# State tiles of 4 states x 32 channels in a fused Mamba layer, with y by a selection matmul

**Profiler page.** One profiled execution on the slowest core, in us unless ns is written; L12 is line 12 of the kernel. 1 busy time (PEld: TensorE's weight loads), 2 busy tenths in 40 slices (PEclk: granted clock), 3 DMA queues, 4 the chain that ended last, 5 costly groups with the idle time before them and its releaser, 6 DMA issues.

```text
span 4523.7 us, 59645 instructions
## 1 busy us (share of the span) xinstructions
PE 3510.4 (78%) x13264; PEld 1777.1 (39%) x13264; DVE 4337.4 (96%) x5201; ACT 2305.5 (51%) x3566; POOL 3163.8 (70%) x1652
## 2 busy tenths in 40 slices
PE   6677877878777787877878778787787878778787
PEld 2334343334334343343433334343343433434443
DVE  5999999999999999999999999999999999999996
ACT  4455555555555555455555555555555555555441
POOL 2666777677776777777777676777767777777773
PEclk8767989989898998989989899898989989899898
DMA  4102122121211212122121221212112121221211
GB/s 166 56 31 80 51 77 71 45 92 38 88 61 59 87 38 87 54 74 75 43 88 48 78 70 45 92 38 87 61 59 87 38 87 54 73 75 34 79 33 54
DMA packets 145997, 300.55 MB, mean 66 GB/s; under 512 B 16641, under 2 KB 17025, under 8 KB 140322
## 3 DMA queue, kind: packets, MB, share of 16 engines
q1 hardware_dynamic: 145570, 295.86, 19.8%
HBM read 228.16 MB, written 67.63 MB: 65 GB/s over the span
## 4 chain that ended last, share of the span: by engine, by line
DVE 58%; issue 28%; PE 10%; DVEq 2%; ACT 1%; DMA 1%; SPq 0%; POOL 0%; ACTq 0%; POOLq 0%
DVE h L810 26%; DVE acc L829 18%; DVE dtu L871 4%; DVE dtu L889 3%; PE pf L337 3%; PE ht L302 2%; DVEq L99 2%; DVE sz L907 2%; DVE acc L823 2%; PE px L403 1%; PE pb L418 1%; DVE stats L839 1%; DVE acc_f L829 1%; PE pb L374 1%; PE px L418 1%
## 5 line engine op out<-in xcount | busy, mean ns | idle before, releaser
L714 POOL TENSOR_TENSOR dbu<-dtu,b_rep 128x1024 f32<-128x1024 f32 x1024 | 2417.0, 2360 | 1216.3 <-DVE h L810 1208.9
L810 DVE TENSOR_TENSOR_SCAN h<-decay,dbu 128x512 f32<-128x512 f32 x2048 | 2471.8, 1207 | 16.6 <-ACT decay L514 16.5
L514 ACT ACTIVATE decay<-delta,a_sb 128x512 f32 (+1 forms) x2048 | 1415.6, 692 | 2020.2 <-DVE h L810 2010.4
L302 PE MATMUL ht<-ident,h 128*128 128x128 f32 x8192 | 1423.2, 303 | 898.6 <-DVE h L810 454.4
L302 PEld LDWEIGHTS ht<-ident,h 128*128 128x128 f32 x8192 | 1014.6, 153 | 2119.6 <-issue 1104.8
L829 DVE SCALAR_TENSOR_TENSOR acc<-ht,c_now,acc 128x512 f32<-128x512 f32 x1792 | 1301.5, 726 | 22.1 <-PE ht L302 20.6
L374 PE MATMUL pb<-xnt_b,w_zt 128*128 128x512 f32 x960 | 499.9, 624 | 11.1 <-ACT yb L629 7.6
L326 PE MATMUL pf<-xnt,w_xt 128*128 128x512 f32 x992 | 504.2, 612 | 4.9 <-DMA w_xt<-in_w_in 2.0
L418 PE MATMUL pb<-wc_sb,acc_f 128*128 128x512 f32 x512 | 302.0, 680 | 3.7 <-DVE acc_f L928 3.7
L418 PE MATMUL px<-wc_sb,acc_f 128*128 128x512 f32 x512 | 277.7, 630 | 0.0
L871 DVE SCALAR_TENSOR_TENSOR dtu<-pf,cw,dtu 128x511 f32 (+1 forms) x372 | 270.8, 728 | 1.9 <-ACT dtu L544 1.1
(11 more groups left out here) (96 smaller groups left out, 2342.1 us busy)
## 6 DMA issues: line engine op xcount, KB each, us to landing
b_rep<-b_dram SPq DMA_DIRECT2D x256, 256.0 KB, 3.3
w_xt<-in_w_in SPq DMA_DIRECT2D x136, 256.0 KB, 2.8
u_dram<-dtu SPq DMA_DIRECT2D x128, 256.0 KB, 2.0
side<-u_dram SPq DMA_DIRECT2D x128, 256.0 KB, 2.9
w_zt<-in_w_in SPq DMA_DIRECT2D x120, 256.0 KB, 3.1
xn_dram<-xnt SPq DMA_DIRECT2D x16, 1024.0 KB, 6.6
side<-in_x SPq DMA_DIRECT2D x64, 256.0 KB, 2.7
xnt_b<-xn_dram SPq DMA_DIRECT2D x15, 1024.0 KB, 5.7
```

Source lines behind the costliest of these rows:

```text
L302: mm = e.transpose(ht[j % 2][:, i, :], h[s % 2][:, i, j * P:(j + 1) * P], ident[:, :])
L514: e.activation(decay[q % 3][:, :], delta[:, turn(b), tile, :], ACT.Exp, bias=0.0, scale=a_sb[:, n:n + 1]).then_inc(n_decay.sem, 1)
L714: e.tensor_tensor(dbu[q % 2][:, :, :], dtu[:, turn(b), tile:tile + 2, :], b_rep[n % 2][:, None, :].broadcast_to([P, 2, TOK]), ALU.mult).th ...
L810: e.tensor_tensor_scan(h[s % 2][:, i, :], decay[q % 3][:, :], dbu[q // 2 % 2][:, i % 2, :], 0.0, ALU.mult, ALU.add).then_inc(n_scan.sem, 1)
```

**Starting point.**

| what | value |
|---|---|
| time, median of 3 | 4522.36 us |
| the profiled execution's own time | 4525.5 us |
| its span | 4523.7 us |
| DVE busy | 4337.4 us (96%), 5201 instructions |
| PE busy | 3510.4 us (78%), 13264 instructions |
| POOL busy | 3163.8 us (70%), 1652 instructions |
| ACT busy | 2305.5 us (51%), 3566 instructions |
| DMA | 300.55 MB, mean 66 GB/s |
| mean granted clock of TensorE | 0.906 |

**Task.**

```python
xn = _layernorm(x)                                   # x: 16 x 512 tokens x 512
xz = einsum('bld,ed->bel', xn, W_in); x, z = split(xz, 2, axis=1)    # 1024 channels each
x = silu(conv4(x) + conv_b)                          # causal, depthwise: u
dt_r, Bm, Cm = split(einsum('bdl,ed->ble', x, W_x), [32, 48], axis=-1)   # 16 states
delta = softplus(einsum('blr,dr->bdl', dt_r, W_dt) + dt_bias)
def step(state, inp):                                # for each of 512 tokens
    dt_t, u_t, B_t, C_t = inp
    dA = exp(dt_t[:, :, None] * A[None])
    state = state * dA + (dt_t * u_t)[:, :, None] * B_t[:, None, :]
    return state, einsum('bdn,bn->bd', state, C_t)   # y_t
y = (y + D * u) * silu(z)
s = (y @ H) @ W_out.T                                # H: Hadamard matrix
out = x0 + s * silu(xn @ sum(factors) / sqrt(8) + bias)
```

**Patch.** A state tile now has 4 states x 32 channels on its 128 partitions. A step is a group of 4 states for one tile of 128 channels: four scans (one for each 32 channels), again 32 steps in a batch. B and C are read from DRAM with each of their rows spread over 32 partitions, and are then full tiles (`b_rep`, `c_rep`). Delta and dt*u are written to DRAM per tile of 128 channels and read back with each group of 32 channels repeated four times (`delta_rep`, `dtu_rep`; eight reads of 256 KB per channel tile).

C times the state is an elementwise product: VectorE does it for two of the four scanned tiles (which it scans into the one PSUM bank `hp`), GpSimd for the other two in one instruction. TensorE sums over the states by four matmuls with the 128 x 32 matrix `sel`, each into 32 partitions of one bank `yp`, where all four steps of a channel tile add up; a matmul with diag(D) starts that sum with D*u. There are no transposes of the state or of y.

Work that GpSimd did leaves it: the product that makes u, the sum in softplus and the gate by silu(z) are now on VectorE, and the D*u addition is the matmul. The table of times is replaced by fixed places within a period of four steps.

```diff
--- before.py
+++ after.py
 # TensorE
-                n_scan.wait_ge(e, b, HALF * (s + 1))
-                n_mac.wait_ge(e, b, TT * s + j - 1)
-                for i in range(HALF):
-                    mm = e.transpose(ht[j % 2][:, i, :], h[s % 2][:, i, j * P:(j + 1) * P], ident[:, :])
+            def skip(b, k):
+                n_gate.wait_ge(e, b, k)
+                n_su.wait_ge(e, b, k + 1)
+                e.matmul(yp[:, :], diag_d[:, k, :], side_u[:, :], start=True, stop=True).then_inc(n_skip.sem, 1)
+            def state_sum(b, s):
+                n_cmd.wait_ge(e, b, 2 * (s + 1))
+                n_cmp.wait_ge(e, b, s + 1)
+                for r in range(RR):
+                    mm = e.matmul(yp[r * CH:(r + 1) * CH, :], sel[:, :], hc[:, s % 2, r, :],
+                                  start=False, stop=True, tile_position=(0, r * CH), skip_group_check=True)
+                mm.then_inc(n_ysum.sem, 1)
 # GpSimd
+                n_scan.wait_ge(e, b, 2 * m - 6)
+                e.tensor_tensor(dbu[:, m % 4, :, :], dtu_rep[:, i % 2, 2 * p:2 * p + 2, :],
+                                b_rep[:, g:g + 1, :].broadcast_to([P, 2, TOK]), ALU.mult).then_inc(n_dbu.sem, 1)
+            def weigh(b, s):
+                n_scan.wait_ge(e, b, RR * (s + 1))
+                e.tensor_tensor(hc[:, s % 2, 1::2, :], hc[:, s % 2, 1::2, :],
+                                c_rep[:, g:g + 1, :].broadcast_to([P, 2, TOK]), ALU.mult).then_inc(n_cmp.sem, 1)
 # VectorE
-                    op = e.scalar_tensor_tensor(out=to[:, tiles, j, :], in0=ht[j % 2][:, :, :], scalar=c,
-                                                in1=acc[:, tiles, j, :], op0=ALU.mult, op1=ALU.add)
+                if r % 2 == 0:
+                    n_dbu.wait_ge(e, b, q // 2 + 1)
+                    n_cmd.wait_ge(e, b, q // 2)
+                if r == 1:
+                    n_ysum.wait_ge(e, b, s - 1)
+                to = hc[:, s % 2, r, :] if r % 2 else hp[:, :]
+                e.tensor_tensor_scan(to, decay[q % 3][:, :], dbu[:, q // 2 % 4, r % 2, :],
+                                     0.0, ALU.mult, ALU.add).then_inc(n_scan.sem, 1)
+            def weigh(b, s, r):
+                e.tensor_tensor(hc[:, s % 2, r, :], hp[:, :], c_rep[:, g, :], ALU.mult).then_inc(n_cmd.sem, 1)
+            def times_delta(b, i):
+                e.tensor_tensor(dts[:, :], px[:, :], u_sb[:, i, :], ALU.mult).then_inc(n_dtu.sem, 1)
 # the DMA queue
+                for r in range(RR):
+                    src = delta_dram[b, i, r * CH:(r + 1) * CH, :].unsqueeze(0).broadcast_to([NN, CH, TOK])
+                    e.dma_start(delta_rep[:, i % 2, r, :], src).then_inc(n_drep[i % 2].sem, 16)
```

More of the change, by code:

```diff
@@ L22 @@
 TT = TOK // P
[L23 to L26, removed]
 NX = RANK + 2 * NS
 EPS = 1e-5
[L31 to L81, removed]
+NN, CH = 4, 32
+RR = P // CH
+GG = NS // NN
+STEPS = DT * GG
+SCANS = STEPS * RR
+SLOTS = GG * RR
 class Count:
@@ L101, in wait_ge, with known, first, final @@
                 e.sem_inc(self.waited, 1)
-def ticks(last):
-    return [tick / 8 for tick in range(8 * last)]
+def known(b):
+    return not isinstance(b, int) or 0 <= b < BATCH
+def first(b):
+    return isinstance(b, int) and b == 0
+def final(b):
+    return isinstance(b, int) and b == BATCH - 1
+def x_task(t, k):
+    return (t + 1, k + 2) if k < DT - 2 else (t + 2, k - DT + 2)
+def dt_task(t, k):
+    return (t, k + 2) if k < DT - 2 else (t + 1, k - DT + 2)
+def rounds(e, round_):
+    round_(0)
+    with e.Fori(1, BATCH - 2) as t:
+        round_(t)
+    round_(BATCH - 2)
+    round_(BATCH - 1)
 def program(nc, x, w_in, w_x, w_dt, w_out, a_log, conv_w, chan, factors, bias, consts,
-            u_dram, xn_dram, b_dram, out):
+            u_dram, xn_dram, bc_dram, delta_dram, dtu_dram, out):
     ctx = ExitStack()
@@ L155, in program @@
         power = sb("power", [P, 1])
[L156 to L163, removed]
+        had = ob[:, 0:P]
         decay = [ps(f"decay{i}", [P, TOK]) for i in range(3)]
-        ht = [ps(f"ht{i}", [P, HALF, P]) for i in range(2)]
+        hp = ps("hp", [P, TOK])
+        yp = ps("yp", [P, TOK])
         pf = ps("pf", [P, TOK])
+        px = ps("px", [P, TOK])
         pb = ps("pb", [P, TOK])
-        px = ps("px", [P, TOK])
-        back_bank = [pb, px]
         n_decay = count("n_decay", SCANS)
@@ L226, in program @@
         n_o = count("n_o", TT)
+        n_sx = count("n_sx", TT, 16)
         n_sum = count("n_sum", TT)
[L228 to L233, removed]
+        n_store = count("n_store", TT, 16)
         p_load = count("p_load", 1, 16)
@@ L265, in y_bank @@
[L265 to L279, removed]
-        block = ctx.enter_context(nc.Block())
[L283 to L293, removed]
+        p_xl = count("p_xl", 1, 16)
@@ new lines, in program @@
+        LOADS = 9
+        wo = delta_rep[:, :, :, :].rearrange("p a b t -> p (a b) t")
+        wh = dtu_rep[:, :, :, :].rearrange("p a b t -> p (a b) t")
+        f_part = ([f_sb[:, :, :], gf[:, :, :]] + [hc[:, i, :, :] for i in range(2)]
+                  + [g_all[:, i * KT:(i + 1) * KT, :] for i in range(2)]
+                  + [dbu[:, 2 * i:2 * i + 2, :, :].rearrange("p a b t -> p (a b) t") for i in range(2)])
+        def x_bank(b, i):
+            return pb if first(b) and i % 2 else pf
@@ new lines, in x_mm, with x_proj @@
+            def x_mm(b, i, ks):
+                for k in ks:
+                    if k == 0:
+                        n_xnt.wait_ge(e, b, TT)
+                        n_u.wait_ge(e, b, i - first(b))
+                        n_wx[i % 2].wait_ge(e, b, i // 2 + 1)
+                    mm = e.matmul(x_bank(b, i)[:, :], w_xt[i % 2][:, k, :], xnt[:, k, :], start=k == 0, stop=k == KT - 1)
+                    if k == KT - 1:
+                        mm.then_inc(n_in.sem, 1)
+            def x_proj(b):
+                n_dtu.wait_ge(e, b, 0)
+                n_dcopy.wait_ge(e, b, 0)
+                n_xnt.wait_ge(e, b + 1, TT) if known(b + 1) and not first(b) else None
+                for i in range(DT):
+                    n_u.wait_ge(e, b, i + 1)
+                    mm = e.matmul(px[0:NX, :], wx_sb[:, i, :], u_sb[:, i, :], start=i == 0, stop=i == DT - 1)
+                mm.then_inc(n_xproj.sem, 1)
@@ new lines, in dt_mm, with x_turn @@
+            def dt_mm(b, i):
+                n_xdbl.wait_ge(e, b, 1)
+                n_dtu.wait_ge(e, b, i)
+                n_dcopy.wait_ge(e, b, i)
+                e.matmul(px[:, :], wdt_sb[0:RANK, i * P:(i + 1) * P], xdbl[0:RANK, :],
+                         start=True, stop=True).then_inc(n_dt.sem, 1)
+            def x_turn(b, j):
+                n_norm.wait_ge(e, b, j + 1)
+                if j == 0:
+                    n_dtu.wait_ge(e, b - 1, 0) if not isinstance(b, int) or b > 1 else None
+                    n_dcopy.wait_ge(e, b - 1, 0) if not isinstance(b, int) or b > 1 else None
+                else:
+                    n_xnt.wait_ge(e, b, j)
+                for k in range(KT):
+                    mm = e.transpose(px[:, k * P:(k + 1) * P], x_in[:, j, k * P:(k + 1) * P], ident[:, :])
+                mm.then_inc(n_xturn.sem, 1)
@@ new lines, in z_mm @@
+            def z_mm(b, i, ks):
+                for k in ks:
+                    if k == 0:
+                        if i == 0:
+                            n_gf.wait_ge(e, b, 0)
+                        elif i <= TT and known(b - 1):
+                            n_o.wait_ge(e, b - 1, i)
+                        else:
+                            n_gf.wait_ge(e, b, i - TT)
+                        n_sz.wait_ge(e, b, i)
+                        n_wz[i % 2].wait_ge(e, b, i // 2 + 1)
+                    n_xback[k].wait_ge(e, b, 1)
+                    mm = e.matmul(pb[:, :], w_zt[i % 2][:, k, :], xnt_b[:, k, :], start=k == 0, stop=k == KT - 1)
+                    if k == KT - 1:
+                        mm.then_inc(n_z.sem, 1)
@@ new lines, in ffn, with out_mm @@
+            def ffn(b, j):
+                n_sz.wait_ge(e, b, TT + j + 1)
+                for k in range(KT):
+                    e.matmul(pb[:, :], xnt_b[:, k, j * P:(j + 1) * P], f_sb[:, k, :], start=k == 0, stop=False)
+                e.matmul(pb[:, :], ones, bias_sb, start=False, stop=True).then_inc(n_ffn.sem, 1)
+            def out_mm(b, j, tiles):
+                for i in tiles:
+                    if i == 0 and final(b):
+                        n_gate.wait_ge(e, b, DT)
+                        n_scan.wait_ge(e, b, SCANS)
+                    elif i == 0:
+                        n_sz.wait_ge(e, b + 1, j + 1)
+                        n_gate.wait_ge(e, b, DT)
+                    mm = e.matmul(o_bank(b, j)[:, :], g_all[:, i, j * P:(j + 1) * P], wc_sb[:, i, :],
+                                  start=i == 0, stop=i == DT - 1)
+                    if i == DT - 1:
+                        mm.then_inc(n_out.sem, 1)
@@ new lines, in period @@
+            def period(t, k):
+                xb, xi = x_task(t, k)
```

(342 more changed lines are left out.)

1052 lines of the change are left out of this document (297 added, 755 removed).

**After the run.** The kernel now needs 6.6% more time.

The kernel after takes 4823.28 us (median of four, 4820.74 to 4828.96) against 4522.61 us for the kernel before in the same series: a ratio of 1.0664, 95% interval 1.0646 to 1.0683. It is slower by 6.6%, and outside the predicted 3900 to 4270 us. The profiled execution has a span of 4821.3 us.

A forecast was written before the change was run, and what follows sets the result against it. VectorE bounded the kernel before; after, VectorE (3720 us) and GpSimd (3738 us) were taken to wait on each other. About 3740 us plus 186 for start and end and about 130 for coupling gave 4060 us, range 3900 to 4270.

The forecast's parts named there:

- the wrong sign: Whole kernel: predicted faster than the kernel before, chance 0.88, with 0.02 for within 0.2% and 0.10 for slower.
- The added transfers spread over periods of some 30 us and need not be waited for: DMA transfers added by the change: claimed to cause no waiting, so no time was added for them.
- VectorE's sum: VectorE's work after the change: 4337 - 1487 + 692 - 83 + 261 = 3720 us.
- GpSimd's sum: GpSimd's work after the change: 3164 + 1208 - 634 = 3738 us, as much as VectorE's.
- the four column strips overlap: TensorE's 512 groups of four narrow matmuls, 640 to 2510 us: taken to mostly overlap, leaving TensorE below 3000 us.
- the slower outcome: Rival on TensorE: strips run in turn, TensorE about 4750 us, kernel about 4850 us; chance of slower 0.10.
- Coupling and start: Beyond VectorE and GpSimd work: 186 us for start and end, about 130 us for coupling, scan waits and less interleaved start.

**Why the prediction was wrong.**

The main cause of the measured outcome: the reads that replicate delta and dt*u begin with a repeat of four, those of B and C with their four states, and they ran on four of the 16 DMA engines (a DMA share of 0.26 with a full queue). A set of eight reads of 256 KB then took 27 us from the first issue to the last landing, in a period that has some 29 us of work and in which the set is issued late. With the same bytes in the same number of reads of delta and dt*u, cut so that 32 partitions come first, the kernel took 4234.3 us in place of 4823.3; with B and C cut that way too, 4170.0 us. Of the 653 us between the two forms, the set of eight makes up 512 to 589: the reads of B and C cut alone gave 141 us (4682.4 us), and 64 us on top of the other cut. With all reads spread the kernel lies inside the predicted range, so this term accounts for the wrong sign.

- **"The added transfers spread over periods of some 30 us and need not be waited for": this step failed.** I compared bytes with a period and took the rate for granted. In the stretches where the set was queued, the DMA share was 0.26 and the rate 96 GB/s; cut by 32 partitions it was 1.07 and 229 GB/s. The Trainium skill, page "DMA: Bandwidth & Descriptors", section "Rules for kernel authors", says that an outermost dimension below 16, such as a leading repeat of c copies, confines a transfer to at most c engines; the trace agrees, 0.26 of 16 engines being four.
- **The step also left out where the reads stand in the queue.** The queue issues in order. The set stood behind the store of u, which is made at the very end of a period, and the data was needed before the end of the next one. VectorE then waited 317 us for a small operation that stood in GpSimd's list behind the products of the next tile. With the store moved behind the set, and the slow reads kept, the kernel took 4590.3 us, 233 us less, and that wait fell to 96 us, as it did with the faster reads. So inside a batch either remedy serves. The 435 us that VectorE waited for C at the batch boundaries fell only with faster reads (to 78 us; with the order alone, to 418), and that is most of the 356 us by which the faster reads beat the new order.
- **VectorE's sum was right.** Forecast 3720 us of busy time, measured 3735. The products with C cost 664 ns against the 676 I took, dt*u 671.
- **GpSimd's sum was right.** Forecast 3738 us, measured 3708.
- **TensorE was right: the four column strips overlap.** I had bounded a group of four narrow matmuls by 1.2 and 4.9 us and put the slower outcome on the upper end, at 4850 us. (The lower end of TensorE's sum, 640 us, is 627 by its own terms.) The measured time is near 4850, but not for that reason: that is chance. TensorE was busy 64% of the span, its groups for 703 us in all, 1.37 us each. Its timeline, at a granted clock of 1.00, shows a whole group (eight records) in 1.06 us, as long as one full matmul (two records) beside it:

```profile
2415.73 1.12 PE L327 MATMUL yp<-side_u,diag_d 128*128 128x512 f32 x2 [1.71 <-DVE g_all L733]
2416.78 1.06 PE L333 MATMUL yp<-hc,sel 128*32 128x512 f32 x8
```

  The Trainium skill, page "TensorEngine Tiling (Array Packing)", section "Key Properties", says that tiles operate independently; the trace agrees with this 1.06 us.
- **Coupling and start were sized too low.** I added 186 us for start and end and 130 us for coupling to the engines' work. The 186 are not start and end alone: the kernel before leaves VectorE idle for 82 us between 400 and 4400 us. With all reads spread the span is 437 us above VectorE's busy time (4169.0 - 3731.6), 121 us more than I added. About 31 us of it are the start (first scan at 153.8 us, before at 123.0). From 400 to 4000 us VectorE is idle for 273 us; its longest waits over the run are 96 us for the small operation in GpSimd's list and 59 us for TensorE's sum over the states. The parts of the rest stay open. A kernel with both the spread reads and the other order was not run.

**What to carry to other kernels.**

Cost an added transfer by its access pattern and not by its bytes: cut a replicating read by its copies, so that a long dimension comes first (here 32 partitions in place of 4 copies), and look at the DMA share in a stretch where the queue has a backlog. In an in-order queue, ask for every read what stands ahead of it and when that is released; here a store that waited for the last product of a period held back the eight reads behind it, and its place alone was worth 233 us. When an off-path engine gets as full as the path engine, small operations behind its large ones (here a power of 0.55 us) turn into waits of the path engine.

**What the runs showed that I had not expected.**

Four times the engines gave these reads about 2.4 times the rate. Four engines moved 96 GB/s, 24 GB/s each; 16 moved 229 GB/s, 14 GB/s each, in the kernel with delta and dt*u cut so that 32 partitions come first, with the same pieces of 2 KB. This is not the most that 16 engines move: in that same run the end of a 1 MB store, in pieces of 8 KB, and the start of a weight load behind it went at 402 GB/s. What holds the replicating reads back is not shown.

```profile
2391.50:2393.50 2.00, 2.00 (x11) 0.35 (x9) 1.90 (x3) 1.40 (x3) 1.00 (x1) 1.00 0.99 402
```

A backlog on four engines slows other transfers of the same queue, whose slowest dimension is the 128 partitions: the median time from issue to landing of a weight tile of 256 KB went from 2.8 us before to 12.8 us after, and was 6.3 us with the set spread. Part 6 of the page after, and of the run with delta and dt*u cut that way:

```profile
w_xt<-in_w_in SPq DMA_DIRECT2D x128, 256.0 KB, 12.8
```

```profile
w_xt<-in_w_in SPq DMA_DIRECT2D x128, 256.0 KB, 6.3
```

An issue is also not free when the engines are behind: issuing a read of `dtu_rep` took the queue 2491 ns at the median in the kernel after and 373 ns once it was spread.
